# Full 128 contraction rows for both halves of the channels in the projections of two attentions

### What is the reference?

```python
# layer 2: 24 inner channels
q = jnp.einsum('oc,bchw->bohw', Wq, x)
k = jnp.einsum('oc,bchw->bohw', Wk, x)
v = jnp.einsum('oc,bchw->bohw', Wv, x)
beta = jax.nn.softmax(jnp.einsum('bchw,bcL->bLhw', q, kf), axis=1)
out = jnp.einsum('bLhw,bcL->bchw', beta, vf)
x = jax.nn.sigmoid(jnp.einsum('oc,bchw->bohw', Wout, out)) * x + x
# layer 3: 96 inner channels, Q, V and K
t = jnp.einsum('bchw,oc->bohw', x, Wt) + bt[None, :, None, None]
Q = t[:, :96]; V = t[:, 96:192]; K = t[:, 192:]
index = jax.nn.softmax(jnp.einsum('bcq,bck->bqk', Qf, Kf) / RDK, axis=1)
out = jnp.einsum('bcq,bqk->bck', Vf, index)
x = jnp.einsum('bchw,oc->bohw', out, Wd) + bd[None, :, None, None] + x
```

### What was edited?

Every projection takes all 128 partitions for half 1 too. The weight tiles of the attentions that were not zeroed before are added to the list that DVE zeroes ahead of the loads (`g_wv`, `h_wq`, `h_wk`, `h_wv`), so that the rows that hold no channel are zero in both operands.

```diff
             def project(t):   # first attention, queries and keys
-                        mm = pe.matmul(slot(key)[0:R3, i * TT:(i + 1) * TT], w[channels(h), h, :],
-                                       x[channels(h), h, t * TT:(t + 1) * TT], start=(h == 0), stop=(h == 1))
+                        mm = pe.matmul(slot(key)[0:R3, i * TT:(i + 1) * TT], w[:, h, :],
+                                       x[:, h, t * TT:(t + 1) * TT], start=(h == 0), stop=(h == 1))
             def project_values(i):
-                        mm = pe.matmul(slot(key)[:, b * DP:b * DP + D], x[channels(h), h, kb * 128:(kb + 1) * 128],
-                                       wv[channels(h), h, :], start=(h == 0), stop=(h == 1))
+                        mm = pe.matmul(slot(key)[:, b * DP:b * DP + D], x[:, h, kb * 128:(kb + 1) * 128],
+                                       wv[:, h, :], start=(h == 0), stop=(h == 1))
             def project_next_keys(i):
-                        mm = pe.matmul(slot(key)[0:kept.h_dim, j * TT:(j + 1) * TT], kept.h_wk[channels(h), h, :],
-                                       x[channels(h), h, c], start=(h == 0), stop=(h == 1))
+                        mm = pe.matmul(slot(key)[0:kept.h_dim, j * TT:(j + 1) * TT], kept.h_wk[:, h, :],
+                                       x[:, h, c], start=(h == 0), stop=(h == 1))
...
             def project(key, w, src, width):   # second attention, keys and queries
-                        mm = pe.matmul(slot(key)[0:D, j * TT:(j + 1) * TT], w[channels(h), h, :], src[channels(h), h, c:c + TT],
+                        mm = pe.matmul(slot(key)[0:D, j * TT:(j + 1) * TT], w[:, h, :], src[:, h, c:c + TT],
                                        start=(h == 0), stop=(h == 1))
             def project_values(i):
-                        mm = pe.matmul(slot(key)[:, k * VS:k * VS + D], x[channels(h), h, kb * 128:(kb + 1) * 128],
-                                       wv[channels(h), h, :], start=(h == 0), stop=(h == 1))
+                        mm = pe.matmul(slot(key)[:, k * VS:k * VS + D], x[:, h, kb * 128:(kb + 1) * 128],
+                                       wv[:, h, :], start=(h == 0), stop=(h == 1))
...
+        self.zeroed.append(self.g_wv)
         by_channel(self.g_wv, v["wvt"], slice(0, n))
...
+        self.zeroed += [self.h_wq[:, :, :], self.h_wk[:, :, :], self.h_wv[:, :, :]]
```

### Where does the old version spend its time?

The page is one execution under the profiler, slowest core; times in us unless marked ns, Lnnn a source line. Parts: engine busy times, 40 slices in busy tenths (PEclk is TensorE's granted clock), DMA queues, the critical chain, the costliest instruction groups (busy, mean ns, idle before and its releaser), DMA issues. The chain is left out here.

```text
span 2423.2 us, 29619 instructions; the slowest of 8 cores (2401.9 to 2423.2 us)
## 1 busy us (share of the span) xinstructions
PE 1963.0 (81%) x11174; PEld 1058.7 (44%) x11174; DVE 1809.5 (75%) x1407; ACT 1156.2 (48%) x1872; POOL 1289.2 (53%) x631
## 2 busy tenths in 40 slices
PE   7986358888788888787877583965999999899998
PEld 3332134454444445444444221432433333277786
DVE  2889259999999999999999546957366666233666
ACT  4574255747575756666665101010124544534554
POOL 0242159999999999999999401313210000033663
PEclk9898669999999999999999896986699999978999
DMA  2367882717163444435261487670000000000000
GB/s 63 104 226 245 243 170 70 212 53 204 52 138 118 126 138 103 154 84 172 62 200 27 120 253 136 114 87 0 0 1 1 1 1 1 1 1 4 7 8 10
DMA packets 114651, 224.65 MB, mean 93 GB/s; under 512 B 43872, under 2 KB 50576, under 8 KB 114128
## 3 DMA queue, kind: packets, MB, share of 16 engines
q1 hardware_dynamic: 114512, 222.78, 35.7%
HBM read 151.73 MB, written 71.01 MB: 92 GB/s over the span
## 5 line engine op out<-in xcount | busy, mean ns | idle before, releaser
L714 POOL TENSOR_TENSOR b_hid<-b_hid,b_c_row 128x1024 f32<-128x1024 f32 x240 | 565.4, 2361 | 51.1 <-ACT b_carry L767 29.8
L860 PE MATMUL b_p_op<-b_diag_b,b_dtx_t 128*128 128x128 f32 x3072 | 398.2, 284 | 165.4 <-DVE b_hid L821 154.6
L860 PEld LDWEIGHTS b_p_op<-b_diag_b,b_dtx_t 128*128 128x128 f32 x3072 | 363.4, 194 | 329.7 <-DVE b_hid L821 184.4
L704 POOL TENSOR_TENSOR b_inp<-ahead_room,b_b_row 128x1024 f32<-128x1024 f32 x192 | 453.7, 2363 | 9.4 <-DMA b_b_row<-row_scratch 9.4
L899 PE MATMUL b_p_y<-b_hid,kept_ident 64*64 64x512 f32 x3072 | 373.1, 596 | 7.1 <-POOL b_hid L714 6.2
L821 DVE TENSOR_TENSOR_SCAN b_hid<-b_decay,b_carry,b_p_op 128x1024 f32<-128x1024 f32 x144 | 335.8, 2332 | 2.7 <-PE b_p_op L860 1.5
L821 DVE TENSOR_TENSOR_SCAN b_hid<-b_p_op,b_carry,b_inp 128x1024 f32<-128x1024 f32 x144 | 336.3, 2335 | 0.0
L767 ACT ACTIVATE b_carry<-b_hid 128x1 f32<-128x1 f32 x384 | 76.3, 199 | 337.3 <-DVE b_hid L821 333.6
L1615 DVE TENSOR_REDUCE g_part_max<-g_p_s 128x1 f32<-128x1024 f32 x128 | 155.2, 1221 | 97.4 <-PE g_p_s L1722 96.5
L763 ACT ACTIVATE b_decay<-ahead_room,ahead_a_neg 128x1024 f32<-128x1024 f32 x192 | 217.6, 1134 | 0.0
L763 ACT ACTIVATE b_p_op<-ahead_room,ahead_a_neg 128x1024 f32<-128x1024 f32 x192 | 211.6, 1102 | 0.1
(11 more groups left out here) (222 smaller groups left out, 3003.4 us busy)
## 6 DMA issues: line engine op xcount, KB each, us to landing
b_c_row<-row_scratch SPq DMA_DIRECT2D x80, 512.0 KB, 17.4
b_b_row<-row_scratch SPq DMA_DIRECT2D x64, 512.0 KB, 16.8
xs_scratch<-a_xs SPq DMA_DIRECT2D x16, 768.0 KB, 6.7
dt_scratch<-a_dt SPq DMA_DIRECT2D x16, 768.0 KB, 7.4
dtx_scratch<-a_dtx SPq DMA_DIRECT2D x16, 768.0 KB, 6.6
ahead_room<-dt_scratch SPq DMA_DIRECT2D x24, 512.0 KB, 3.6
ahead_room<-dtx_scratch SPq DMA_DIRECT2D x24, 512.0 KB, 3.6
ahead_room<-xs_scratch SPq DMA_DIRECT2D x24, 512.0 KB, 5.6
```

The source lines that it names most:

```text
L704: pool.tensor_tensor(inp[:, turn % NI, :], dtx[:, g % 2, :], b_row[:, i, :], ALU.mult).then_inc(s["input_pool"], 1)
L714: pool.tensor_tensor(h, h, c_row[:, i, :], ALU.mult).then_inc(s["product_pool"], 1)
L860: mm = pe.matmul(p_op[:, u % NS, block_of(b)], dtx_t[:, g % 2, block_of(b)], diag_b[:, k, block_of(b)], start=True, stop=True)
```

### How fast was the old version?

| | |
|---|---|
| time, median of 3 runs | 2425.67 us (2422.78 to 2441.68) |
| profiled execution, its own time | 2425.03 us |
| its span, slowest core (core 4) | 2423.2 us |
| spans of the cores | 2401.9 to 2423.2 us |
| mean granted clock of the cores | 0.924 to 0.933 |
| TensorE busy (matmul) | 1963.0 us, 81% |
| TensorE weight loads | 1058.7 us, 44% |
| VectorE / ScalarE / GpSimd busy | 1809.5 / 1156.2 / 1289.2 us |

### Faster or slower?

New time over old: 0.9731, so faster.

The changed kernel takes 2361.99 us (median of 4 runs, 2361.32 to 2364.11) against 2428.93 us (4 runs, 2422.78 to 2441.68): a ratio of 0.9731 with a 95% interval of 0.9705 to 0.9757, or about 65 us. In some comparisons further down a few runs fell in a slower state of the chip, in which the cores of one die show a lower clock; all times and ratios given there leave these runs out.

The account below looks back on a forecast made before the run. The prediction took TensorE, slowed by its clock, to bound both projection stretches: 31 + 17 = 48 us at most, about a third held back, so 2425.7 - 33 = 2392 us, range 2374 to 2426.

Parts of the forecast that it names:

- placed the gain: Projections of the first attention (1681 to 1770 us) and second (2144 to 2209 us): TensorE sets the pace, clock 0.65 and 0.74.
- the clock would recover: In both projection stretches: at full clock 89 us would become 58 and 65 us would become 48.
- half-empty matmuls: Projections alternating 128 by 96 and 64 by 96: the 64-row ones were taken to let the clock fall.
- four new memsets: In the scan: the added zeroing was claimed too small to count; no size given.
- a 64-row matmul takes what a 128-row one takes, 870 against 872 ns: Projection matmuls: equal durations, so full rows were claimed to cost nothing.
- should keep about a third of it: Of 48 us: 24-column value matmuls, clock ramp and waits for DVE and GpSimd hold back about a third, leaving 33 us.
- the clock's 48 us: Both projection stretches: the most a full clock could gain, 31 + 17 = 48 us, all on PE.
- The waits for VectorE and GpSimd: Projection stretches: a faster PE meets waits for DVE and GpSimd, one part of the third held back; no size alone.
- the 33 us: Whole kernel: the gain expected from both projection stretches, after about a third of 48 us is held back.

### Why the gain was twice the forecast

The main cause of the measured 65 us: before, every projection put a 64-row matmul beside a 128-row one. TensorE stalled at each such change of shape, 0.12 to 0.17 us at full clock, and in the stretches where they alternated its granted clock fell, to 0.67 at the median of the cores in the projections of the first attention (0.93 after). It is this alternation that had to go, not the empty rows: with 65 rows for the second half instead of 64 the kernel took 2362.66 us, and with 96 rows in both halves (channels 96 to 127 left out), the same mean as before, 2365.59 us, against 2361.99 us with 128. In what follows the first stretch is the projections of the first attention, up to the scores that follow its row maxima, and the second runs from the first to the last projection of the second attention.

What the prediction had right:

- It placed the gain. Both projection stretches were bound by TensorE and by its clock, 0.70 and 0.87 from cut to cut on the slowest core, and there 39.4 and 28.9 us went (slowest core before against slowest core after); all else moved by 2 us or less, but for the 5.4 us by which the core came to them later.
- It said that the clock would recover. It is 0.95 and 0.98 there now, on the slowest core after. The reason given, half-empty matmuls, is a part of it. Rows do count: with 64 rows in both halves (channels 64 to 127 left out) and hardly a stall left the first stretch ran at 0.56. But with 96 rows in both it ran at 0.94, and with 128 and 64, the same mean, at 0.67.
- It put the four new memsets down as too small to count: they take 98 ns once and 218 ns three times on VectorE, 0.75 us in all, near 299 us, at the start of the scan.

Where it failed: the step "a 64-row matmul takes what a 128-row one takes, 870 against 872 ns", from which it took the price of the alternation to be nothing and the whole gain to be clock. Both numbers are true and say nothing on the matter, since each of the two forms stood behind the other, and both are means over two levels of the clock: whatever a change of shape cost, both forms paid it. With one form alone they are 592 ns. The projection of keys at the end of the first attention had a sign of the price in the profile of before, at a clock of 1.00: records of up to 670 ns beside a median of 592. Its 12 matmuls took 11.7 us and now take 9.9 us, 0.15 us for each. The values of the second attention lose as much, those of the first 0.12 us. The first stretch has 32 matmuls of queries and keys and 64 of values, so 12.5 us; the 12 keys between the stretches are 1.8 us, and the second stretch has 76, so 11.4 us. Together about 26 us were left out of the sum.

By this ledger, an estimate, the first stretch gained 38.4 us at the median of the cores, 12.5 of stall and 26 of clock, and the second 15.0 us, 11.4 of stall and 3.6 of clock. Between the slowest core of before and that of after the stretches shrank by 39.4 and 28.9 us, since in the second the clock of the former had fallen further: 24 us of stall and about 44 us of clock in the two. The division takes the stall at its full-clock price; at 1.2 GHz a change among queries and keys measured 0.24 us instead of 0.17, and that surplus is counted as clock.

The second step that failed is "should keep about a third of it", the part of the clock's 48 us that waits, small matmuls and the ramp of the clock were to hold back. The waits for VectorE and GpSimd that a faster TensorE was to meet hardly came: PE is busy for 64.4 of 68.6 us in the first stretch and 143.8 of 146.0 us in the second, so it idles for 4.2 and 2.2 us, against 4.0 and 1.7 us before. The 44 us of clock lie within the bound of 48 us. As a bound on the whole gain it was too low for want of the stalls, and the 33 us were lower still by a deduction that had no row behind it.

The Trainium skill, "TensorEngine Tiling (Array Packing)", section "Key Properties", has a mechanism that fits: "Changing tiling mode (not just tile) drains the TensorE". Its list of modes has some of 64 rows and none between these and 128. This case's runs agree with it: 64 beside 128 rows stalls for 0.12 to 0.17 us at a change, 65 beside 128, or 96 in both halves, doesn't. That a 64-row matmul ran in another mode is inferred from this edge; no run shows the mode itself. Nor was a drain told apart from a weight load that can't be made ahead: among queries and keys the stall is as long as one load to within 0.04 us at both clocks, but among the values of the first attention it is 0.12 us beside loads of 0.19 us.

Of the clock the Trainium skill, "TensorE: Matmul & The Clock Gate", says in "What's actually happening" that it is set by how busy the engine has been. The trace agrees only in part: PE shows as busy for 12 of 12 us at 0.50 with 64 rows in both halves, and holds the clock at 96 rows with the same number of matmuls.

What stays open: by what the alternation lowers the clock. With half the changes taken away by turning the order of the halves, the clock of the first stretch rose from 0.67 to 0.69 only at the median (0.66 to 0.83 over the cores); with queries and keys at full rows it was 0.88 although the values still stalled, and with the values at full rows it was 0.72. So stalls alone don't set it. Nor do the runs rule out that a 64-row matmul counts for less to the clock than one of 65 rows, beside the stall or in place of it.

### What carries over to other kernels?

Where matmuls of 64 rows alternate with ones of 128 in one accumulation, zero the spare rows of both operands and let all of them take all 128. The added rows cost no time here, and each change of shape cost 0.12 to 0.17 us at full clock. Passing 64 is enough against the stall, but not always for the clock: with 65 rows in both halves the first stretch ran at 0.56. To see it in a profile, read the distance from start to start in a stretch of constant clock, not the durations, and compare with a stretch of one shape only. Where TensorE is always busy and the granted clock is still at half, look for few rows and for matmuls of 64 rows beside larger ones before looking for waits; and compare the cores, because the slowest one may owe its place to a clock that the others kept.

### What did the runs show of the hardware?

- 64 and 65 rows are different things for TensorE: 128 beside 64 stalls, 128 beside 65 doesn't (11.7 against 9.9 us for the same 12 matmuls that project keys).
- The stall is not one fixed time: at full clock 0.17 us where 512 columns are streamed against 96 weight columns, 0.17 us with 96 against 128, and 0.12 us with 24 against 128.
- A stretch in which TensorE hardly waits can stay near half clock: 115.6 us at 0.54, PE busy for 113.8 of them, with 64 rows in both halves. The second stretch of the same kernel, with scores of 96 rows between its projections, ran at 0.95 at the median of the cores, and at 0.91 on this one.
- The clock near its edge differs between cores of one execution: in the second stretch of the kernel before five cores took 161.8 to 161.9 us, two 168.1 us, and one 174.9 us, with the same instructions; the metric sees only the last of them.
- With queries and keys alone at full rows the second stretch took 169.1 us at the median, against 161.9 us before. Whether the edit did that is not shown: it is one execution of each kernel, with five cores of eight at 169.1 us or more against three at 168.1 us or more.
